# Row sums of squares in a gated delta rule kernel: from transposes and reductions to matmuls with a column of ones

## The chip, the cores and the metric

The kernel runs on one core of a Trainium2 chip. The metric is the device time of one execution in microseconds (us). TensorE (PE in the views; PEld is its weight load) multiplies, VectorE is DVE, ScalarE is ACT, GpSimd is POOL, and SyncE (SP) issues most transfers.

## The reference

Four sequences of 512 tokens with 512 features pass through a bidirectional recurrent mix with decay (twice), a gated delta rule attention with 16 query/key heads and 32 value heads of size 128, and a linear layer whose weights are set to two values. The part that the change touches is the normalisation of queries and keys, ahead of the chunked delta rule:

```python
def _rmsnorm(x, eps=EPS):
    return x * jax.lax.rsqrt(jnp.mean(x * x, axis=-1, keepdims=True) + eps)
...
q = _rmsnorm(q) * inv
k = _rmsnorm(k) * inv
```

Here q and k have come out of a projection, a causal convolution over four tokens and a silu. What is needed of them is one sum of squares over the 128 features, for each token.

## The kernel before, in words

There are three phases: the first mix with its gates, the attention, and the second mix's product with the linear layer. All data is f32; the projections and the triangular inversion use a rounded f32 format (fp32r) that TensorE takes in one record, where an f32 matmul is two records.

The attention phase loops over 64 iterations, 16 groups (one query/key head with its two value heads) times four sequences, and two more to drain. It is a software pipeline of three stages: iteration i works on item l = i (query/key projection, convolution, decay matrices), on m = i - 1 (value and z projections, inversion of the triangular matrix in eleven products) and on n = i - 2 (the recurrence over four chunks of 128 tokens, norm, output projection). Each engine runs a `body` of 20 slots (k = 0 to 19) whose order is written out by hand, and the engines are held together by counting semaphores. So the place of an operation in an engine's body decides what it waits behind.

Features lie along the partitions: `qkT2[p]` holds keys in half 0 and queries in half 1, 128 features by 512 tokens each, and p alternates between iterations. A sum over features is thus a sum over partitions, and the kernel before gets at it as follows.

- Keys: `key_products` (slot 9 of TensorE) multiplies each chunk of keys with itself into bank x0 and with the queries into bank rc. The diagonal of the first product holds the sums. `key_sums` on VectorE (slot 10) multiplies bank x0 by the identity into `sq` and reduces over the free axis.
- Queries: `query_tokens` (slot 10 of TensorE) transposes the four chunks into bank x1, `query_squares` on ScalarE (slot 10) squares them from there into `sq`, and `query_sums` on VectorE (slot 12) reduces.
- `small` on VectorE (slot 12) adds the epsilon terms, and gives `sk_ready`, for which POOL (irk), ScalarE (`exp_small`) and TensorE (output block 1, which reuses bank x1) wait.

Around this place TensorE's order is: in slot 9 product 0 of both heads, half of the z projection, `key_products` (which waits for `ktok_ready`); in slot 10 product 1, `query_tokens`, `heads_t` (transposes of the normed heads, which wait for `vtok_ready`); in slot 11 product 2 and the other half of z projection 1; then products and output blocks in turn. A product waits until the one before it was copied out of its bank, by ScalarE (`slot`, `lower`, `pinv` copies, line 999) or added by VectorE (`finish_product`). ScalarE's order is: silu of the keys and the eight activations of `copy_ktok` and silu of z in slot 8; the copies of product 0 and the four activations of `copy_vtok` in slot 9; the copies of product 1 and `query_squares` in slot 10; later `exp_decay` and `exp_small`. VectorE's order is `heads` (slot 10), a scan of the second mix in two of four iterations, `key_sums`, `gate_heads` (slot 11, waits for `heads_t`), `query_sums`, `small`.

`sq` is the same buffer as `cacc`, in which the convolutions accumulate. `ones` is a column of ones, 128x1.

Of the kernel before, what the change touches and what calls it, by code (L numbers as in the profile page):

```python
# [7 lines left out]
ALU = mybir.AluOpType  # L8
# [3 lines left out]
P = 128  # L12
# [5 lines left out]
CH = 128  # L18
# [12 lines left out]
def sl(i, n):  # L31
    return bass.ds(i * n, n)
# [443 lines left out]
def attention_phase(nc, ctx, t):  # L476

    with ExitStack() as c:
# [6 lines left out]
        def sem(name):  # L485
# [40 lines left out]
              ("gct", "gneg", "bct", "edd", "cneg", "oss", "rarg", "rstd")}  # L526

        sm2 = [{n: sb(f"{n}{i}", [P, NCH, HPG]) for n in ("egp", "egn", "edec", "egl", "cpos")} for i in range(2)]
        sums = sb("sums", [P, 2, NCH])
        skt = sb("skt", [P, NCH])  # L530
        irk = sb("irk", [P, NCH])
        rk2 = sb("rk2", [P, NCH])
# [5 lines left out]

        names = ("xs0_in xs1_in wqk_split wv_split wz_split wqk_in wv_in wz_in wout_in gb_in v_cols_ready qk_cols_ready v_full qk_full z_full "
                 "v_tap0_ready qk_tap0_ready v_conv_done qk_conv_done v_ready qk_ready z_ready "  # L540
                 "gathered block_in_loaded block_inverted block_stored inv16_loaded qtok_full squares_ready sk_ready exps_ready irk_ready ktok_full ktok_ready kk_full kq_products_full vtok_full "
                 "vtok_ready gneg_ready masked decay_ready b_ready lower_ready "
                 "kq_full w_ready oq_ready u_full u_ready os_full s_ready o_ready ss_ready rarg_ready "
                 "rstd_ready h_ready ht_full ht_ready op_full op_ready attn_ready "
# [116 lines left out]
        def _(pe):  # L661
# [60 lines left out]
                    ins = mm(rc[:, sl(h, HD)], attn2[p][:, h, ch, :], uvec[:, h, :], start=True, stop=True)  # L722
                ins.then_inc(S["os_full"], 1)

            def query_tokens(l, m, p):

                if m is not None:
                    W("z_ready", 2 * m + 1)
                for ch in range(NCH):
                    ins = nc.tensor.transpose(x1[:, sl(ch, HD)], qkT2[p][:, 1, sl(ch, CH)], ident[:, :])  # L730
                ins.then_inc(S["qtok_full"], 1)

            def key_products(l, m, p):
                W("qk_ready", 2 * l + 2)
# [81 lines left out]
            def body(l, m, n, b):  # L816


                L, A, B, p = l is not None, m is not None, n is not None, b % 2

                def hop(f, ch):
                    if B:
                        f(n, p, ch)

                def proj(kind, i, *ks):
                    if (L if kind == "qk" else A):
                        for k in ks:
                            proj_quarter(kind, i, k, m, n, l, p if kind == "qk" else 1 - p)

                def out(j, h):  # L830
                    if B:
                        out_half(n, m, l, j, h)

                proj("v", 0, 0, 1)
                if A:
                    W("attn_ready", 2 * m + 2)
                hop(hop_u, 0)
                proj("v", 0, 2, 3)
                hop(hop_os, 0)
                proj("v", 1, 0)  # L840
                hop(hop_kq, 1)
                proj("v", 1, 1)
                hop(hop_u, 1)
                proj("v", 1, 2, 3)
                hop(hop_os, 1)
                proj("qk", 0, 0)
                hop(hop_kq, 2)
                proj("qk", 0, 1)
                hop(hop_u, 2)
                proj("qk", 0, 2, 3)  # L850
                hop(hop_os, 2)
                proj("qk", 1, 0)
                hop(hop_kq, 3)
                proj("qk", 1, 1)
                hop(hop_u, 3)
                proj("qk", 1, 2, 3)
                hop(hop_os, 3)
                proj("z", 0, 0, 1)
                if A:
                    key_tokens(m, n, 1 - p)  # L860
                proj("z", 0, 2, 3)
                if A:
                    value_tokens(m, n)
                for k in range(FIRST, SLOTS):
                    if A:
                        for h in range(HPG):
                            product(m, n, k - FIRST, h, 1 - p)
                    if k == 9:
                        proj("z", 1, 0, 1)
                        if L:  # L870
                            key_products(l, m, p)
                    elif k == 10:
                        if L:
                            query_tokens(l, m, p)
                        if B:
                            heads_t(n, m)
                    elif k == 11:
                        proj("z", 1, 2, 3)
                    elif k == 12:
                        out(0, 0)  # L880
                    elif k == 13:
                        out(0, 1)
                    elif k == 14:
                        out(1, 0)
                    elif k == 15:
                        out(1, 1)
                    elif k == 16:
                        out(2, 0)
                        out(2, 1)
                    elif k == 17:  # L890
                        out(3, 0)
                    elif k == 18:
                        out(3, 1)
# [5 lines left out]
        def _(act):  # L899
# [31 lines left out]
                    ins = a(junk[:, :], oraw[:, ch, h, :], ACT.Square, accum_out=sm["oss"][:, ch, h:h + 1])  # L931
                ins.then_inc(S["ss_ready"], 1)

            def query_squares(l):
                W("qtok_full", l + 1)
                a(sq[:, 0, :], x1[:, :], ACT.Square).then_inc(S["squares_ready"], 1)

            def exp_decay(l):
                W("gneg_ready", l + 1)
# [48 lines left out]
            def body(l, m, n, b):  # L988
# [4 lines left out]
                for k in range(SLOTS):  # L993
# [19 lines left out]
                    if L:  # L1013
# [7 lines left out]
                            silu("qk", l, 0, qkT2[p][:, 1, :])  # L1021
                        elif k == 8:
                            silu("qk", l, 1, qkT2[p][:, 0, :])
                        elif k == 10:
                            query_squares(l)
                        elif k == 12:
                            exp_decay(l)
                        elif k == 13:
# [25 lines left out]
        def _(dve):  # L1054
# [60 lines left out]
                v.scalar_tensor_tensor(out=sm["rarg"][:, :, :], in0=sm["oss"][:, :, :], scalar=1.0 / HD,  # L1115
                                       in1=qe[p][:, :].unsqueeze(2).to_broadcast([P, NCH, HPG]), op0=ALU.mult, op1=ALU.add).then_inc(S["rarg_ready"], 1)

            def key_sums(l):

                work = sq[:, 1, :].rearrange("p (c s) -> p c s", s=CH)  # L1120
                W("kk_full", l + 1)
                v.tensor_tensor(work, x0[:, :].rearrange("p (c s) -> p c s", s=CH), ident[:, :].unsqueeze(1).to_broadcast([P, NCH, CH]), ALU.mult)
                dve.drain()
                v.tensor_reduce(sums[:, 0, :], work, AX.X, ALU.add)

            def query_sums(l):

                W("squares_ready", l + 1)
                v.tensor_reduce(sums[:, 1, :], sq[:, 0, :].rearrange("p (c s) -> p c s", s=CH), AX.X, ALU.add)

            def small(m, p):

                dve.drain()
                W("masked", 2 * m + 2)
                v.tensor_scalar(skt[:, :], sums[:, 0, :], HD * EPS, None, ALU.add)
                v.tensor_scalar(qe[p][:, :], sums[:, 1, :], HD * EPS, HD * EPS * HD * EPS, ALU.mult, ALU.add)
                v.tensor_tensor(sm["edd"][:, :, :], glast[:, :, :],
                                sm["gct"][:, :, :], ALU.subtract).then_inc(S["sk_ready"], 1)
                g, b = m // BATCH, m % BATCH
# [78 lines left out]
            def body(l, m, n, b):  # L1218
# [6 lines left out]
                for k in range(SLOTS):  # L1225
# [27 lines left out]
                    if L:  # L1253
# [7 lines left out]
                            conv_tap("qk", l, 1, 2)  # L1261
                        elif k == 8:
                            conv_tap("qk", l, 1, 3)
                        elif k == 10:
                            if b == 1:
                                mix_backward(*mix_unit(l))
                            elif b == 2:
                                mix_forward(*mix_unit(l))
                            key_sums(l)
                        elif k == 12:  # L1270
                            query_sums(l)
                            small(l, p)
                        elif k == 13:
                            b_matrix(l, 0, p)
# [3 lines left out]
                            attention_weights(l, 0, p)  # L1278
                        elif k == 17:
                            attention_weights(l, 1, p)  # L1280
                    if B and k in (15, 16, 17):
                        add_out(n, {15: 0, 16: 1, 17: 2}[k])

# [306 lines left out]
```

## Time and profile before

| what | value |
|---|---|
| median of 3 runs | 3567.91 us (3564.91 to 3568.44) |
| profiled execution, its own time | 3568.44 us |
| its span, first to last instruction | 3566.7 us |
| mean granted TensorE clock | 0.986 |
| TensorE busy | 3243.9 us, 91% |
| VectorE busy | 2580.4 us, 72% |
| ScalarE busy | 1987.0 us, 56% |
| GpSimd busy | 1592.8 us, 45% |

The page and its views come from one execution, recorded by the hardware profiler. A row names line, engine, operation, output<-inputs, shape and count. The end of a matmul's record is modelled and matmuls overlap, so the pace of a stream is read from the starts of its records, not from their durations. A wait is put down to the engine that released it last.

### The profile page before, as it was taken

How to read it: one execution, taken by the hardware profiler on the slowest of the kernel's cores; microseconds unless marked ns; L12 is line 12 of the kernel's file. 1: busy time of each engine (PE TensorE's matmuls, PEld its weight loads, DVE VectorE, ACT ScalarE, POOL GpSimd, SP SyncE). 2: the span in 40 equal slices, each digit the busy share in tenths (PEclk: the TensorE clock that was granted, in tenths of full speed). 3: DMA queues.
4: the chain of work that ended last, by engine and by line, in shares of the span. 5: the costliest groups of instructions: out<-in, count | busy, mean ns of one | idle time of the engine just before them, and what ended most of it. 6: DMA issues, size and time to landing. Idle time of an engine off the chain costs nothing. (4 is left out here: it accounts for less than half of the span.)

```text
span 3566.7 us, 57349 instructions
## 1 busy us (share of the span) xinstructions
PE 3243.9 (91%) x18210; PEld 2520.5 (71%) x18210; DVE 2580.4 (72%) x5351; ACT 1987.0 (56%) x4826; POOL 1592.8 (45%) x2825
## 2 busy tenths in 40 slices
PE   0259999999999999999999999999999999999977
PEld 0247777777777777777777777777777777777753
DVE  7747777777777777777777777777777777777743
ACT  6735556555655556555655556555655556555631
POOL 7643534454453534454453534444453535444310
PEclk9989999999999999999999999999999999999988
DMA  3312222222222222222222222222222222222102
GB/s 118 118 55 72 83 79 80 57 80 78 68 62 81 83 80 74 63 80 78 68 63 81 83 78 72 66 80 78 68 63 81 83 77 70 70 80 78 38 8 106
DMA packets 295389, 265.68 MB, mean 74 GB/s; under 512 B 221584, under 2 KB 250384, under 8 KB 285840
## 3 DMA queue, kind: packets, MB, share of 16 engines
q1 hardware_dynamic: 286160, 131.99, 15.2%
q10 hardware_dynamic: 8928, 130.03, 9.9%
q8 instruction: 146, 2.39, 0.3%
q14 instruction: 155, 1.27, 0.1%
HBM read 232.30 MB, written 29.62 MB: 73 GB/s over the span
## 5 line engine op out<-in xcount | busy, mean ns | idle before, releaser
L689 PE MATMUL x<-xs,w_high 128*128 128x512 f32 x3072 | 1053.8, 424 | 23.5 <-POOL w_low L1338 12.8
L922 ACT ACTIVATE uvec<-rb,cpos 128x128 f32<-128x128 f32 x512 | 160.0, 364 | 870.1 <-PE rb L709 870.1
L689 PE MATMUL x<-xs,w_low 128*128 128x512 f32 x1536 | 608.6, 396 | 0.0
L689 PEld LDWEIGHTS x<-xs,w_high 128*128 128x128 f32 x3072 | 525.9, 191 | 87.4 <-POOL w_low L1338 13.2
L999 ACT ACTIVATE slot<-lane 128x512 fp32r<-128x512 f32 x640 | 356.3, 628 | 252.6 <-PE lane L813 252.6
L1321 POOL TENSOR_TENSOR block_step<-block_in 64x14 f32<-64x14 f32 (+6 forms) x896 | 229.9, 257 | 337.2 <-DMA block_in<-blocks_dram 215.8
L1378 POOL TENSOR_TENSOR rstd<-rarg,powers 128x8 f32<-128x8 f32 x64 | 106.0, 1656 | 534.9 <-DVE rarg L1115 534.9
L689 PEld LDWEIGHTS x<-xs,w_low 128*128 128x128 f32 x1536 | 289.7, 189 | 66.4
L813 PEld LDWEIGHTS lane<-pinv,slot 128*128 128x128 f32 x1536 | 200.3, 192 | 190.0 <-ACT slot L999 98.3
L1297 POOL TENSOR_TENSOR lower<-bt,offdiag 128x512 fp32r<-128x512 f32 x128 | 170.9, 1336 | 321.1 <-DVE bt L1171 321.1
L1078 DVE SCALAR_TENSOR_TENSOR cacc<-x,cwv,cacc 128x511 f32<-128x511 f32 (+2 forms) x384 | 281.7, 747 | 38.8 <-ACT cacc L909 4.1
L1078 DVE SCALAR_TENSOR_TENSOR cacc<-x,cwqk,cacc 128x511 f32<-128x511 f32 (+2 forms) x384 | 281.2, 746 | 27.6 <-ACT cacc L909 6.4
L1323 POOL TENSOR_TENSOR block_in<-block_in,block_step 64x14 f32<-64x14 f32 (+6 forms) x896 | 236.8, 264 | 131.1 <-issue 5.9
L813 PE MATMUL lane<-pinv,slot 128*128 128x128 f32 x1536 | 246.2, 299 | 50.9 <-ACT slot L999 46.6
L778 PE MATMUL x<-vT,w_out 128*128 128x512 f32 x512 | 278.4, 627 | 0.9 <-DVE vT L1159 0.9
L1104 DVE SCALAR_TENSOR_TENSOR wvec<-ra,egn,vtok 128x128 f32<-128x128 f32 x384 | 117.0, 346 | 174.0 <-PE ra L698 174.0
L1390 POOL TENSOR_TENSOR irk<-skt,powers 128x4 f32<-128x4 f32 x64 | 65.2, 1019 | 389.9 <-PE x L689 389.7
L1171 DVE SCALAR_TENSOR_TENSOR bt<-cacc,cneg,gb 128x128 f32<-128x128 f32 x512 | 210.5, 473 | 5.6 <-ACT gb L945 0.9
L931 ACT ACTIVATE junk<-oraw 128x128 f32<-128x128 f32 x512 | 159.0, 311 | 39.9 <-DVE oraw L1098 1.1
L1153 DVE TENSOR_TENSOR oraw<-oraw,rstd 128x1024 f32<-128x1024 f32 x64 | 129.0, 2015 | 61.2 <-POOL rstd L1378 61.2
L1311 POOL TENSOR_TENSOR gb<-gb,causal 128x512 f32<-128x512 f32 x128 | 164.3, 1283 | 18.5
L1187 DVE TENSOR_TENSOR pinv<-lane,pinv 128x512 fp32r<-128x512 f32 x256 | 163.4, 676 | 2.9 <-PE lane L813 2.9
(230 smaller groups left out, 7398.1 us busy)
## 6 DMA issues: line engine op xcount, KB each, us to landing
xs<-mix_dram ACTq DMA_DIRECT2D x62, 2048.0 KB, 7.8
gb<-cum_dram SPq DMA_DIRECT2D x128, 256.0 KB, 4.4
w_in<-in_w_qkvz SPq DMA_DIRECT2D x48, 512.0 KB, 4.1
w_out<-in_w_out SPq DMA_DIRECT2D x16, 512.0 KB, 4.3
blocks_dram<-bt SPq DMA_DIRECT2D x512, 8.0 KB, 1.5
inverse_dram<-block_out SPq DMA_DIRECT2D x64, 128.0 KB, 2.2
inv<-inverse_dram SPq DMA_DIRECT2D x512, 16.0 KB, 1.8
xacc<-in_x SPq DMA_DIRECT2D x4, 1024.0 KB, 11.2
```

The lines of the kernel that those rows point to most:

```text
L689: ins = mm(PROJ_BANK[kind][i][:, :], w, x, start=(k == 0 and j == 0), stop=(k == KC - 1 and j == 2))
L778: ins = mm(OUT_BANK[j][:, :], w_out[:, h, sl(j, P)], hT[:, h, :], start=(h == 0), stop=(h == HPG - 1))
L813: ins = mm(lane[h][:, sl(ch, CH)], a, b, start=True, stop=True)
L922: ins = a(uvec[:, h, :], rb[:, sl(h, HD)], ACT.Copy, scale=sm2[p]["cpos"][:, ch, h:h + 1])
L999: a(DEST[job][:, h, :, :].rearrange("p c s -> p (c s)"), lane[h][:, :], ACT.Copy).then_inc(copied[h], 1)
L1078: ins = v.scalar_tensor_tensor(out=cacc[:, i, j:SEQ], in0=PROJ_BANK[kind][i][:, 0:SEQ - j], scalar=weights[:, i, 3 - j:4 - j], in1=cacc[:, ...
L1171: ins = v.scalar_tensor_tensor(out=pair[p][:, h, ch, :], in0=kks[:, ch, :], scalar=sm["cneg"][:, ch, h:h + 1], in1=decay[:, h, ch, :], op0 ...
L1187: ins = v.tensor_tensor(pinv[:, h, :, :], made, pinv[:, h, :, :], ALU.add)
L1297: ins = g.tensor_tensor(lower[:, h, :, :], pair[p][:, h, :, :], t["offdiag"][:, :].unsqueeze(1).to_broadcast([P, NCH, CH]), ALU.mult)
L1311: g.tensor_tensor(x, x, t["causal"][:, :].unsqueeze(1).to_broadcast([P, NCH, CH]), ALU.add).then_inc(S["masked"], 1)
L1321: g.tensor_tensor(step, block_in[:, 0:i, i:i + 1].to_broadcast(shape), block_in[:, i:i + 1, i + 1:BLK].to_broadcast(shape), ALU.mult)
L1323: g.tensor_tensor(block_in[:, 0:i, i + 1:BLK], block_in[:, 0:i, i + 1:BLK], step, ALU.add)
```

## The change

- The four query transposes, the square of the transposed queries, the product of bank x0 with the identity and both reductions are taken out, with the buffer `sums`.
- `squares_qk` on ScalarE, in slot 9 between the copies of product 0 and `copy_vtok`, squares both halves of `qkT2[p]` (128x1024) into `sq`, after a drain.
- `key_sums` on TensorE, in the place of `query_tokens`, waits for it and makes eight f32 matmuls: 128x128 squares stationary, the 128x1 column of ones moving, each into one column of bank x1.
- `small` waits for these and reads the sums from bank x1.
- The calls of the mix scans on VectorE stand outside the `elif` chain now, still in slot 10.

```diff
--- before.py
+++ after.py
@@ -526,7 +526,6 @@
               ("gct", "gneg", "bct", "edd", "cneg", "oss", "rarg", "rstd")}
 
         sm2 = [{n: sb(f"{n}{i}", [P, NCH, HPG]) for n in ("egp", "egn", "edec", "egl", "cpos")} for i in range(2)]
-        sums = sb("sums", [P, 2, NCH])
         skt = sb("skt", [P, NCH])
         irk = sb("irk", [P, NCH])
         rk2 = sb("rk2", [P, NCH])
@@ -538,7 +537,7 @@
 
         names = ("xs0_in xs1_in wqk_split wv_split wz_split wqk_in wv_in wz_in wout_in gb_in v_cols_ready qk_cols_ready v_full qk_full z_full "
                  "v_tap0_ready qk_tap0_ready v_conv_done qk_conv_done v_ready qk_ready z_ready "
-                 "gathered block_in_loaded block_inverted block_stored inv16_loaded qtok_full squares_ready sk_ready exps_ready irk_ready ktok_full ktok_ready kk_full kq_products_full vtok_full "
+                 "gathered block_in_loaded block_inverted block_stored inv16_loaded sq_ready sums_full sk_ready exps_ready irk_ready ktok_full ktok_ready kk_full kq_products_full vtok_full "
                  "vtok_ready gneg_ready masked decay_ready b_ready lower_ready "
                  "kq_full w_ready oq_ready u_full u_ready os_full s_ready o_ready ss_ready rarg_ready "
                  "rstd_ready h_ready ht_full ht_ready op_full op_ready attn_ready "
@@ -722,13 +721,15 @@
                     ins = mm(rc[:, sl(h, HD)], attn2[p][:, h, ch, :], uvec[:, h, :], start=True, stop=True)
                 ins.then_inc(S["os_full"], 1)
 
-            def query_tokens(l, m, p):
-
+            def key_sums(l, m):
+
+                W("sq_ready", l + 1)
                 if m is not None:
                     W("z_ready", 2 * m + 1)
-                for ch in range(NCH):
-                    ins = nc.tensor.transpose(x1[:, sl(ch, HD)], qkT2[p][:, 1, sl(ch, CH)], ident[:, :])
-                ins.then_inc(S["qtok_full"], 1)
+                for i in range(2):
+                    for ch in range(NCH):
+                        ins = mm(x1[:, 4 * i + ch:4 * i + ch + 1], sq[:, i, sl(ch, CH)], t["ones"][:, :], start=True, stop=True)
+                ins.then_inc(S["sums_full"], 1)
 
             def key_products(l, m, p):
                 W("qk_ready", 2 * l + 2)
@@ -871,7 +872,7 @@
                             key_products(l, m, p)
                     elif k == 10:
                         if L:
-                            query_tokens(l, m, p)
+                            key_sums(l, m)
                         if B:
                             heads_t(n, m)
                     elif k == 11:
@@ -931,9 +932,9 @@
                     ins = a(junk[:, :], oraw[:, ch, h, :], ACT.Square, accum_out=sm["oss"][:, ch, h:h + 1])
                 ins.then_inc(S["ss_ready"], 1)
 
-            def query_squares(l):
-                W("qtok_full", l + 1)
-                a(sq[:, 0, :], x1[:, :], ACT.Square).then_inc(S["squares_ready"], 1)
+            def squares_qk(p):
+                act.drain()
+                a(sq[:, :, :].rearrange("p i s -> p (i s)"), qkT2[p][:, :, :].rearrange("p i s -> p (i s)"), ACT.Square).then_inc(S["sq_ready"], 1)
 
             def exp_decay(l):
                 W("gneg_ready", l + 1)
@@ -1021,8 +1022,8 @@
                             silu("qk", l, 0, qkT2[p][:, 1, :])
                         elif k == 8:
                             silu("qk", l, 1, qkT2[p][:, 0, :])
-                        elif k == 10:
-                            query_squares(l)
+                        elif k == 9:
+                            squares_qk(p)
                         elif k == 12:
                             exp_decay(l)
                         elif k == 13:
@@ -1115,25 +1116,13 @@
                 v.scalar_tensor_tensor(out=sm["rarg"][:, :, :], in0=sm["oss"][:, :, :], scalar=1.0 / HD,
                                        in1=qe[p][:, :].unsqueeze(2).to_broadcast([P, NCH, HPG]), op0=ALU.mult, op1=ALU.add).then_inc(S["rarg_ready"], 1)
 
-            def key_sums(l):
-
-                work = sq[:, 1, :].rearrange("p (c s) -> p c s", s=CH)
-                W("kk_full", l + 1)
-                v.tensor_tensor(work, x0[:, :].rearrange("p (c s) -> p c s", s=CH), ident[:, :].unsqueeze(1).to_broadcast([P, NCH, CH]), ALU.mult)
+            def small(m, p):
+
                 dve.drain()
-                v.tensor_reduce(sums[:, 0, :], work, AX.X, ALU.add)
-
-            def query_sums(l):
-
-                W("squares_ready", l + 1)
-                v.tensor_reduce(sums[:, 1, :], sq[:, 0, :].rearrange("p (c s) -> p c s", s=CH), AX.X, ALU.add)
-
-            def small(m, p):
-
-                dve.drain()
+                W("sums_full", m + 1)
                 W("masked", 2 * m + 2)
-                v.tensor_scalar(skt[:, :], sums[:, 0, :], HD * EPS, None, ALU.add)
-                v.tensor_scalar(qe[p][:, :], sums[:, 1, :], HD * EPS, HD * EPS * HD * EPS, ALU.mult, ALU.add)
+                v.tensor_scalar(skt[:, :], x1[:, 0:4], HD * EPS, None, ALU.add)
+                v.tensor_scalar(qe[p][:, :], x1[:, 4:8], HD * EPS, HD * EPS * HD * EPS, ALU.mult, ALU.add)
                 v.tensor_tensor(sm["edd"][:, :, :], glast[:, :, :],
                                 sm["gct"][:, :, :], ALU.subtract).then_inc(S["sk_ready"], 1)
                 g, b = m // BATCH, m % BATCH
@@ -1261,14 +1250,7 @@
                             conv_tap("qk", l, 1, 2)
                         elif k == 8:
                             conv_tap("qk", l, 1, 3)
-                        elif k == 10:
-                            if b == 1:
-                                mix_backward(*mix_unit(l))
-                            elif b == 2:
-                                mix_forward(*mix_unit(l))
-                            key_sums(l)
                         elif k == 12:
-                            query_sums(l)
                             small(l, p)
                         elif k == 13:
                             b_matrix(l, 0, p)
@@ -1278,6 +1260,11 @@
                             attention_weights(l, 0, p)
                         elif k == 17:
                             attention_weights(l, 1, p)
+                    if L and k == 10:
+                        if b == 1:
+                            mix_backward(*mix_unit(l))
+                        elif b == 2:
+                            mix_forward(*mix_unit(l))
                     if B and k in (15, 16, 17):
                         add_out(n, {15: 0, 16: 1, 17: 2}[k])
```

## Rows read from the trace of the kernel before

**Rows 1.** The page, part 1: busy time of each engine, share of the span.

```profile
PE 3243.9 (91%) x18210; PEld 2520.5 (71%) x18210; DVE 2580.4 (72%) x5351; ACT 1987.0 (56%) x4826; POOL 1592.8 (45%) x2825
```

**Rows 2.** Windows: the attention loop; busy us (instructions), granted clock, DMA share, GB/s.

```profile
218.00:3376.00 3158.00, 3050.02 (x17454) 2388.40 (x17453) 2339.97 (x5028) 1800.91 (x4562) 1437.61 (x2674) 0.99 0.26 73
```

**Rows 3.** Instructions of line 730: duration in ns, first and last start in us.

```profile
L730 PE MATMUL x<-ident,qkT x256: 272/273/298, 218.0 to 3376.2; 128*128 128x128 f32 x128
```

**Rows 4.** Waits of TensorE, 218 to 3376 us: total us, times, longest us.

```profile
PE lane L813 <- ACT slot L999: 45.8, 62, 1.8
PE x L739 <- ACT ktok L976: 34.4, 62, 0.8
```

**Rows 5.** Timeline of TensorE: start us, us, instructions, [idle before].

```profile
1715.88 1.13 PE L739 MATMUL x<-qkT 128*128 128x128 f32 x8 [0.53 <-ACT ktok L976]
1716.85 1.06 PE L739 MATMUL rc<-qkT 128*128 128x128 f32 x8
1717.66 1.09 PE L813 MATMUL lane<-lower,inv 128*128 128x128 f32 x8
1718.59 0.63 PE L730 MATMUL x<-ident,qkT 128*128 128x128 f32 x4
1719.05 0.60 PE L767 MATMUL ra<-ident,oraw 128*128 128x128 f32 x4
1719.49 0.60 PE L767 MATMUL rb<-ident,oraw 128*128 128x128 f32 x4
1719.84 1.09 PE L813 MATMUL lane<-slot 128*128 128x128 f32 x8
```

**Rows 6.** Timeline of TensorE: wide matmuls of the loop and the last phase.

```profile
1720.77 0.68 PE L689 MATMUL x<-xs,w_high 128*128 128x512 f32 x2
...
1722.20 1.00 PE L813 MATMUL lane<-slot 128*128 128x128 f32 x8
...
3508.13 55.20 PE L1500 MATMUL fb<-base,bwT 128*128 128x512 f32 x128 [0.69 <-ACT bwT L1456]
```

**Rows 7.** Timeline of TensorE in the first phase.

```profile
66.66 7.06 PE L463 MATMUL gate<-wba,mixed 128*128 128x64 f32 x32 [66.66 <-DVE mixed L388]
...
195.76 3.60 PE L472 MATMUL gate<-ident,gcol 128*32 128x128 f32 x16 [0.79 <-DVE gcol L449]
```

**Rows 8.** Instructions of line 463: duration in ns, first and last start in us.

```profile
L463 PE MATMUL gate<-wba,mixed x128: 421/421/477, 66.7 to 174.5; 128*128 128x64 f32 x128
```

**Rows 9.** Timeline of ScalarE.

```profile
1715.58 0.65 ACT L917 ACTIVATE gate_z<-x 128x512 f32<-128x512 f32 x1
1716.06 1.14 ACT L999 ACTIVATE slot<-lane 128x512 fp32r<-128x512 f32 x2
1717.01 0.92 ACT L985 ACTIVATE vtok<-ra,irk 128x256 f32<-128x256 f32 x2
1717.72 0.94 ACT L985 ACTIVATE vtok<-rb,irk 128x256 f32<-128x256 f32 x2
1718.44 1.20 ACT L999 ACTIVATE slot<-lane 128x512 fp32r<-128x512 f32 x2
...
1722.40 0.60 ACT L917 ACTIVATE gate_z<-x 128x512 f32<-128x512 f32 x1 [0.79 <-PE x L689]
```

**Rows 10.** Groups of instructions: busy us, mean ns, idle before; ScalarE.

```profile
L950 ACT ACTIVATE mix_e<-mix_e 128x1024 f32<-128x1024 f32 x16 | 16.8, 1050 | 0.0
```

**Rows 11.** The same view, VectorE.

```profile
L1124 DVE TENSOR_REDUCE sums<-cacc 128x4 f32<-128x512 f32 x64 | 43.9, 686 | 4.7
L1122 DVE TENSOR_TENSOR cacc<-x,ident 128x512 f32<-128x512 f32 x64 | 43.7, 683 | 26.1 <-PE x L739 26.1
...
L1129 DVE TENSOR_REDUCE sums<-cacc 128x4 f32<-128x512 f32 x64 | 43.3, 677 | 2.5 <-ACT cacc L936 2.5
```

**Rows 12.** Timeline of VectorE.

```profile
1721.77 0.17 DVE L1135 TENSOR_SCALAR skt<-sums 128x4 f32<-128x4 f32 x1
...
1724.67 0.69 DVE L1185 TENSOR_TENSOR pinv<-lane,inv 128x512 fp32r<-128x512 f32 x1 [1.67 <-PE lane L813]
```

## The prediction

> **What bounds the kernel now.** I read the page first. TensorE is busy 91% of the span [rows 1]. That is an average over three phases, so I read the attention loop alone: between the first and the last query transposes, 218 to 3376 us, TensorE is busy 3050.0 of 3158 us at a granted clock of 0.99, VectorE 2340.0 and ScalarE 1800.9 [rows 2]. The first and the last of the 256 query transposes start at 218.0 and 3376.2 us, 63 iterations apart [rows 3], so an iteration is 50.1 us and TensorE is idle (3158 - 3050)/63 = 1.7 us of it. The waits name nearly all of that which is not start-up: 34.4 us for ktok and 45.8 us for a slot copy, both from ScalarE [rows 4], 0.55 and 0.73 us an iteration. The rest of the loop is TensorE working through a written order. So the reader is to see that a microsecond added to or taken from TensorE's order in each iteration counts nearly whole, 63 times, and that work taken off VectorE counts only if TensorE waits for it. VectorE is no releaser of a wait of any size in that list.
>
> **What the change does to TensorE.** It takes out four transposes of an iteration, from the slot ahead of the head transposes. Three such groups follow each other at 1718.59, 1719.05 and 1719.49 us [rows 5]: 0.46 and 0.44, so four cost 0.44 us.
>
> It adds eight f32 matmuls, each with 128x128 squares stationary and one column of ones moving. An f32 matmul is two records: the eight of `key_products` stand as x8 and x8, from 1715.88 to 1717.66 us [rows 5]. So the addition is 16 pairs of weight load and matmul. No row has one moving column; what does a pair cost then? Four readings bear on it.
> - The 16 pairs of `key_products`, 128 columns each, take 1717.66 - 1715.88 = 1.78 us, 0.111 each [rows 5].
> - The products in the rounded format go at the same pace: 8 pairs in 1718.59 - 1717.66 = 0.93 us, 0.116 each [rows 5]. Yet 512 columns of that format cost only 1722.20 - 1720.77 = 1.43 us for the six pairs of a half projection, 0.238 each [rows 6]. Four times the columns for twice the time: at 128 columns something other than columns sets the pace.
> - In f32 the time looks proportional: 128 pairs of 512 columns in 55.2 us, with the last one's 0.6 taken off, are 0.43 each [rows 6], 3.9 times the 0.111 of 128 columns. This alone would let one column cost nothing.
> - Below 128 columns there is one row: 32 pairs with 64 columns in 7.06 us; with the last one's 0.42 taken off, 6.64/31 = 0.214 each [rows 7]. Beside it stand 16 pairs with 128 columns, but only 32 stationary columns: (3.60 - 0.42)/15 = 0.212 each [rows 7]. Half the columns saved nothing, where the stationary tile had its full 128. A 64-column record lasts 0.421 us there [rows 8], where one of 128 columns lasts 0.273 in the loop at a granted clock of 0.99 [rows 2, 3], so I read the early stretch as TensorE at its lower level, 1.2 GHz. At 2.4 GHz, 0.214 is 0.107.
>
> The value consistent with all four is a pace set by the larger of two things, the moving columns and the load of 128 f32 columns of weights, and the load is 0.107 to 0.112 us. I take 0.111: 16 x 0.111 = 1.78 us. From above, the row as it stands, 0.214, gives 3.42 us; from below, proportionality gives nearly 0. I take the first because the 64-column row is the nearest to one column.
>
> TensorE's order grows by 1.78 - 0.44 = 1.34 us an iteration. For the 63 iterations between, that is +84.4 us; the first iteration, in which TensorE mostly waits, I count at nothing (its sums take longer than its transposes did, but the Square and a reduction that followed the transposes fall away).
>
> On TensorE's price the Trainium skill (TensorE: Matmul & The Clock Gate, section Back-to-back issue gap) speaks against mine: start to start never falls below some 25 ns however small N is, and 1 to 64 columns are put at that floor. By it 16 pairs would be an estimated 0.4 us, no more than the transposes. Its own section adds that a stream of loads and matmuls is slower than the isolated gap, and the 64-column row here, 0.214 us, is far from it. What that floor would do is rival C.
>
> **ScalarE.** Each iteration loses a Square of 512 columns and gets one of 1024, earlier: after the two copies at 1716.06 and ahead of `copy_vtok`. Neighbouring 512-column activations start 0.48 us apart (1715.58 to 1716.06) [rows 9], and mix_e's 128x1024 takes 1.05 [rows 10]. The drain holds the square until the copies end, 1716.06 + 1.14 = 1717.20; it ends at about 1718.3. TensorE asks for it at 1718.55 to 1718.59, after its product [rows 5]. The cover is those products, and the margin 0.25 us; I cost the new wait at nothing. From above, a square that takes the 1.20 us of the two copies at 1718.44 [rows 9], and a hand-over longer than the margin, put it late by 0.1 to 0.3 us; I take the 0.3 as the bound, 19 us. Behind the square stands vtok: its four activations start at 1717.01 and end at 1718.66 [rows 9], now 0.19 us later by the drain and 0.95 by the square (twice 0.48): 1719.1 for head 0 and 1719.8 for head 1. Behind vtok stand the copies of the second product, from 1718.44 to 1719.64, now to 1720.8. The head transposes wait for vtok, but TensorE gets to them at 1718.59 + 1.78 = 1720.4, and to the product behind them at 1719.84 + 1.34 = 1721.2. So both are hidden, by the new matmuls themselves: were these free, ScalarE would be late instead. With vtok of head 1 at 1719.8 and its transposes 0.44, and head 0's copy ready 1.14 us later than its 1719.15, the product at 1719.84 would begin at 1720.3. I keep 0.45 us for that case.
>
> The next wait of ScalarE, 0.79 us ahead of gate_z at 1722.40, is for TensorE's second z projection [rows 9]. From there its copies, the exps and the slot copy for which TensorE waits 0.73 us follow from a TensorE event, so this chain moves along with the longer order and its wait is not used up. The ktok wait lies ahead of the change, behind the convolution. I count neither as absorbing anything.
>
> **VectorE and the rest.** VectorE loses a multiply of 0.683 and reductions of 0.686 and 0.677 us [rows 11], 2.05 us an iteration, 131 us in all. Only `small` and what follows it could use them: it starts at 1721.77 [rows 12], behind the two `gate_heads`, which wait for the head transposes, and the second reduction. It moves back by TensorE's 1.34 us and forward by that reduction's 0.68, to about 1722.4. Its `sk_ready` is wanted by TensorE ahead of out block 1, by POOL's irk and by ScalarE's exps, all later than that. I cost this at nothing; the cover is the 1.7 us that VectorE now idles ahead of its next pinv addition at 1724.67 [rows 12]. If it were gone, 0.6 us late would be seen. The move of the two mix scans leaves them where they were in VectorE's order. No DMA and no queue changes.
>
> **Sum.** The profiled execution took 3568.44 us, its span is 3566.7, and it is the slowest of three with median 3567.91. 3568.4 + 84.4 = 3652.8, say 3653 us, 2.4% longer; against the median the difference is the same 84.
>
> **The rivals.**
> - A2, the load is slower still or the square is late: the 0.3 us of the square gives 3653 + 19 = 3672; a pair at 0.214 gives (3.42 - 0.44) x 63 = +188, 3756.
> - B, columns do count down to a base. The line through 0.116 (128) and 0.238 (512) in rounded format meets one column at 0.075: 16 x 0.075 = 1.2, +0.76 x 63 = +48 us, 3616. For it: the two rows. Against it: 64 columns cost no less than 128.
> - C, pairs nearly free, and ScalarE becomes the bound, late with vtok and the next copies: +0.45 x 63 = +28, 3597. For it: f32's proportional rows, and the 1.14 us that vtok moves.
> - D, the opposite side: pairs priced by their columns, with ScalarE's shift not felt. TensorE's order is then 0.44 us shorter, -28 us, 3541. It decides from 0.44/16 = 0.027 us a pair. Against it is the 64-column row, at four times that at the higher level, and C's timing.
> - E, the waits absorb it. If the slot wait and the ktok wait (1.28 us) both shrink, 1.34 - 1.28 leaves +4 us, 3572; with the slot wait alone, 0.61 x 63 = +38, 3607. For it: they are TensorE's only idle time. Against it: both hang on events of TensorE's own, or lie ahead of the change.
>
> **How the numbers follow.** My forecast 0.78, A2 0.05, B 0.07, C 0.03, D 0.02, E 0.05 (0.02 whole, 0.03 in part). The predicted time is 3653. My forecast's own bounds are 0.107 a pair without the drain (3568 + 1.27 x 63 = 3648) and the late square (3672). The range reaches down towards B, to 3622, and up to 3672: left out are A2's high end, C, D, E and most of B, some 0.18. A change under 0.2%, 7 us, can't be told from none. Faster is D, 0.02, and I give it 0.03; the same is E whole, 0.02; slower is the rest, 0.95.
>
> **What would show it.** In the changed profile the 16 pairs of the sums should stand 1.7 to 1.8 us from first to last start, without a wait for the square ahead of them; the interval between iterations should be 51.5 us; TensorE's waits should still be ktok and slot at 0.55 and 0.73 us; VectorE's busy time should be some 130 us less, with its idle time for TensorE up. The forecast is wrong if a pair costs under 0.09 us or over 0.13, if the head transposes wait for vtok, or if the slot wait shrinks by the time that was added.

## The result, and the profile after

| | before | after |
|---|---|---|
| median, 4 runs each | 3567.10 us (3564.91 to 3568.44) | 3673.78 us (3671.62 to 3674.81) |
| profiled execution | 3568.44 us | 3675.09 us |
| its span | 3566.7 us | 3673.2 us |
| mean granted TensorE clock | 0.986 | 0.980 |

The ratio is 1.0299, 95% interval 1.0281 to 1.0317: the change costs 107 us. The prediction said 3653 us, 3622 to 3672. The direction and most of the size were right. The time lies above the range, by 2 us: the sum had 84 of the 107 us, and nearly all of the other 22 have a cause that the prediction did not have. The page, part 1, and then from part 2 the clock row:

```profile
PE 3349.1 (91%) x18978; PEld 2623.9 (71%) x18978; DVE 2456.2 (67%) x5159; ACT 2027.6 (55%) x4826; POOL 1597.0 (43%) x2825
...
PEclk9979999999999999999999999999999999999988
```

TensorE has 768 instructions more than in [rows 1] (16 pairs for 4, in 64 iterations) and 105 us more of busy time; VectorE has 124 us less, and it bought nothing. TensorE's share stayed at 91%, because the span grew with it: the share alone would say that nothing happened. The waits of TensorE in the loop, 218 to 3480 us (total, times, longest), answer to [rows 4]:

```profile
PE lane L814 <- ACT slot L1000: 46.0, 62, 1.4
PE x L740 <- ACT ktok L977: 34.6, 62, 0.6
```

They were 45.8 and 34.4. Nothing was absorbed and no wait of any size was added, so what grew is the time that TensorE itself works. The timeline of TensorE at the place of [rows 5], in an ordinary iteration:

```profile
1715.23 1.13 PE L740 MATMUL x<-qkT 128*128 128x128 f32 x8 [0.56 <-ACT ktok L977]
1716.20 1.06 PE L740 MATMUL rc<-qkT 128*128 128x128 f32 x8
1717.01 1.09 PE L814 MATMUL lane<-lower,inv 128*128 128x128 f32 x8
1717.94 1.89 PE L731 MATMUL x<-ones,cacc 128*128 128x1 f32 x16
1719.69 0.63 PE L768 MATMUL ra<-ident,oraw 128*128 128x128 f32 x4
1720.16 0.60 PE L768 MATMUL rb<-ident,oraw 128*128 128x128 f32 x4
1720.52 1.09 PE L814 MATMUL lane<-slot 128*128 128x128 f32 x8
1721.44 0.68 PE L688 MATMUL x<-xs,w_high 128*128 128x512 f32 x2
```

The 16 one-column pairs take 1719.69 - 1717.94 = 1.75 us, 0.11 each, as long as those with 128 columns above them. There is no wait ahead of them, and none ahead of the head transposes. ScalarE at the same place, answering to [rows 9]:

```profile
1715.41 1.14 ACT L1000 ACTIVATE slot<-lane 128x512 fp32r<-128x512 f32 x2
1716.63 1.06 ACT L937 ACTIVATE cacc<-qkT 128x1024 f32<-128x1024 f32 x1
1717.60 0.82 ACT L986 ACTIVATE vtok<-ra,irk 128x256 f32<-128x256 f32 x2
1718.31 0.84 ACT L986 ACTIVATE vtok<-rb,irk 128x256 f32<-128x256 f32 x2
```

The square ends at 1717.69, 0.25 us ahead of the first sum, and vtok ends at 1719.15, ahead of the transposes at 1719.69.

I measured the interval between iterations from the start of the first query transpose before, and of the first one-column matmul after. Its median is 50.19 us before and 51.52 after: +1.34 us. But 12 of the 63 intervals after are 53.0 to 53.4 us, and before there is none like that. This is how one of the 12 looks, a timeline of TensorE in the changed kernel:

```profile
1042.49 1.09 PE L814 MATMUL lane<-lower,inv 128*128 128x128 f32 x8
1043.42 1.89 PE L731 MATMUL x<-ones,cacc 128*128 128x1 f32 x16
1045.17 0.64 PE L768 MATMUL ra<-ident,oraw 128*128 128x128 f32 x4
1045.65 0.60 PE L768 MATMUL rb<-ident,oraw 128*128 128x128 f32 x4
1046.00 1.16 PE L814 MATMUL lane<-slot 128*128 128x128 f32 x8
1046.96 1.16 PE L688 MATMUL x<-xs,w_high 128*128 128x512 f32 x2
1047.92 0.63 PE L688 MATMUL x<-xs,w_low 128*128 128x512 f32 x1
1048.35 1.05 PE L688 MATMUL x<-xs,w_high 128*128 128x512 f32 x2
1049.20 0.63 PE L688 MATMUL x<-xs,w_low 128*128 128x512 f32 x1
1049.62 1.33 PE L814 MATMUL lane<-slot 128*128 128x128 f32 x8
```

Up to 1046.96 it is the iteration above. Then the six pairs of the half projection take 1049.62 - 1046.96 = 2.66 us, where in [rows 6] they take 1.43, and nothing waits. The windows view has the reason; the columns are TensorE's busy time, the granted clock, the DMA share and GB/s, and the second window is an ordinary stretch:

```profile
1046.90:1050.30 3.40, 3.40 (x12) 0.50 0.13 46
1095.00:1098.40 3.40, 3.40 (x33) 1.00 0.02 5
1357.50:1360.90 3.40, 3.40 (x12) 0.50 0.01 2
1668.10:1671.50 3.40, 3.40 (x13) 0.50 0.26 91
```

The granted clock is at half, 1.2 instead of 2.4 GHz, for 3.4 us. Between 300 and 3400 us there are twelve such stretches in the changed kernel and none in the one before. Each begins 0.7 to 1.9 us after the last one-column matmul of an iteration has started. TensorE did not idle ahead of them either; here is the window ahead of the first one shown, with the busy time of TensorE, its weight loads, VectorE, ScalarE and GpSimd, then clock and DMA:

```profile
1043.50:1046.90 3.40, 3.40 (x33) 3.40 (x33) 1.05 (x2) 2.33 (x7) 0.41 (x1) 1.00 0.39 113
```

The twelve long intervals are 1.6 us over the median on average, 19 us together. The 63 intervals as a whole grew from 3157.8 to 3261.5 us, by 103.7: 63 x 1.34 = 84 and these 19. The other 3 us of the 107 lie ahead of the first sums and behind the last.

### The profile page after: what moved, and what is told of

It reads as the page before. It is cut to its first block and busy times, and to the rows that moved or that the text cites. A ratio compares the mean times of both kernels' runs of the same rounds, so it can differ in the third digit from the quotient of the medians.

```text
span 3673.2 us, 58820 instructions
## 1 busy us (share of the span) xinstructions
PE 3349.1 (91%) x18978; PEld 2623.9 (71%) x18978; DVE 2456.2 (67%) x5159; ACT 2027.6 (55%) x4826; POOL 1597.0 (43%) x2825
## 5 line engine op out<-in xcount | busy, mean ns | idle before, releaser
L1148 DVE SCALAR_TENSOR_TENSOR vT<-ra,normw,gate_z 128x512 f32<-128x512 f32 x64 | 48.1, 751 | 235.4 <-PE ra L768 235.4
L1174 DVE TENSOR_TENSOR pinv<-lane,inv 128x512 fp32r<-128x512 f32 x128 | 82.6, 686 | 161.3 <-PE lane L814 161.3
```

## The experiments

The theory after the result has two parts: the pairs are paced by their weight loads, 0.11 us each, which is 84 us; and nearly all of the other 22 us are the clock, which falls because the long stretch of one-column matmuls gives TensorE's array hardly anything to do. The rivals: for the clock, that loads in a row bring it down, or simply more work in all; for the pairs, that part of the 1.34 us is something else.

A caution on the times: what stands behind the last sums took 183 to 193 us in the profiled executions, with 34 to 61 us of it at half clock (191 and 61 in the kernel before, 185 and 34 in wide16). Two totals can differ by up to 10 us for that alone, so the intervals of the loop are the better measure.

**wide64, wide16: more columns in the same pairs.** The edit of wide64; wide16 has 16 in place of 64.

```diff
-ins = mm(x1[:, 4 * i + ch:4 * i + ch + 1], sq[:, i, sl(ch, CH)], t["ones"][:, :], start=True, stop=True)
+ins = mm(x1[:, sl(4 * i + ch, 64)], sq[:, i, sl(ch, CH)], t["ones"][:, :].to_broadcast([P, 64]), start=True, stop=True)
...
-v.tensor_scalar(skt[:, :], x1[:, 0:4], HD * EPS, None, ALU.add)
+v.tensor_scalar(skt[:, :], x1[:, 0:256:64], HD * EPS, None, ALU.add)
```

> The changed kernel with 64 columns of ones moving instead of one (the column repeated), so each sum is written 64 times over; the result is read from every 64th column. The theory: a pair of weight load and matmul is paced by the load of 128 f32 columns, 0.111 us, whatever moves up to 64 columns, so the quiet iteration stays at 51.5 us; and the 22 us beyond the sum of the prediction are twelve stretches of 3.4 us at half the granted clock, which follow the one-column matmuls because hardly anything moves in them. With 64 columns these stretches go: 3567 + 84 = 3651 us, granted clock 1.00 through the loop. Rival one: loads in a row bring the clock down, however many columns move: 3673 us, the stretches stay. Rival two: columns count from a base (0.075 us at one column, 0.095 at 64): 16 x 0.02 x 63 = 20 us more than the changed kernel, 3694 us.

> The same with 16 columns. The theory: quiet iteration 51.5 us again, and fewer halved stretches than twelve, or none: 3651 to 3673 us. Rival one (loads alone bring the clock down): 3673. Rival two (columns count): 16 x 0.005 x 63 = 5 us more than the changed kernel, 3679.

wide64 took 3652.33 us, ratio to the kernel before 1.0237 (1.0222 to 1.0253), wide16 3652.06 us, 1.0240 (1.0223 to 1.0257). Both have the median interval at 51.52 us. In wide16 not one interval has the extra 1.5 us; wide64 has one of 53.1, the second, at the start of the loop, where every kernel here, the one before too, has 40 us or more at half clock between 200 and 300 us. From 300 us on neither has a stretch at half clock. Timeline of TensorE in wide64, then the windows from 330 to 3440 us of wide64 and of wide16:

```profile
1708.73 1.95 PE L731 MATMUL x<-ones,cacc 128*128 128x64 f32 x16
1710.52 0.61 PE L768 MATMUL ra<-ident,oraw 128*128 128x128 f32 x4
```

```profile
330.00:3440.00 3110.00, 3025.63 (x17611) 1.00 0.25 72
330.00:3440.00 3110.00, 3025.40 (x17614) 1.00 0.26 72
```

Sixty-four times the columns, 1.79 us instead of 1.75, and the kernel is 21 us faster than with one column; the 63 intervals take 3244.3 us (wide16: 3242.6), where the changed kernel has 3261.5. The same loads stand in the same row, so loads in a row don't bring the clock down; nor do columns count from a base.

**split: the same one-column matmuls in two stretches.**

```diff
-                for i in range(2):
-                    for ch in range(NCH):
-                        ins = mm(x1[:, 4 * i + ch:4 * i + ch + 1], sq[:, i, sl(ch, CH)], t["ones"][:, :], start=True, stop=True)
+                for ch in range(NCH):
+                    mm(x1[:, ch:ch + 1], sq[:, 0, sl(ch, CH)], t["ones"][:, :], start=True, stop=True)
+
+            def query_sums(l):
+                for ch in range(NCH):
+                    ins = mm(x1[:, 4 + ch:5 + ch], sq[:, 1, sl(ch, CH)], t["ones"][:, :], start=True, stop=True)
...
                     elif k == 11:
                         proj("z", 1, 2, 3)
+                        if L:
+                            query_sums(l)
```

> The changed kernel with the four matmuls of the queries' sums moved behind the second half of z projection 1, so that the one-column matmuls stand in two stretches of 0.9 us instead of one of 1.8. The same instructions run. The theory: iteration 51.5 us, and fewer or no halved stretches: 3651 to 3660 us. The rival, that the lost clock comes from the sum of the work and not from the stretch: 3673 us.

3648.62 us, ratio 1.0231 (1.0215 to 1.0246). The median interval is 51.57 us, and no long one is among them but the second, 53.0, as in wide64. The timeline of TensorE shows the two halves, 0.86 and 0.81 us; the window has the clock:

```profile
1709.71 1.00 PE L730 MATMUL x<-ones,cacc 128*128 128x1 f32 x8
1710.57 0.63 PE L771 MATMUL ra<-ident,oraw 128*128 128x128 f32 x4
...
1713.89 0.95 PE L734 MATMUL x<-ones,cacc 128*128 128x1 f32 x8
1714.70 1.09 PE L817 MATMUL lane<-slot 128*128 128x128 f32 x8
```

```profile
330.00:3440.00 3110.00, 3023.93 (x17599) 1.00 0.25 72
```

The work is the changed kernel's, instruction for instruction; only its grouping differs, and 25 us are gone. Between the profiled executions the difference is 22 us, 15 in the loop (the 63 intervals take 3246.9 us) and 6 behind it. So it is the unbroken stretch that costs the clock, and not the amount of work.

**twice: a stretch twice as long.**

```diff
-                for i in range(2):
+                for i in (0, 1, 0, 1):
```

> The changed kernel with the eight sums computed twice over, 32 one-column pairs in a row. The theory: a quiet iteration is 51.5 + 16 x 0.111 = 53.3 us, and halved stretches in more iterations: 3567 + 197 = 3764 us at least with the twelve stretches 3785, and up to 3870 if each iteration has one. The rival without a clock effect of the stretch: 3673 + 112 = 3785 us with twelve stretches as before.

3886.51 us, ratio 1.0895 (1.0878 to 1.0911), 213 us above the changed kernel; 16 x 0.111 x 63 = 112 of them are pairs. The median interval is 54.93 us, which is 51.5 + 1.8 and 1.6 more; it is no longer one iteration in five that pays the clock but nearly each, and 11 of the 63 (56.4 to 56.6 us) pay for twice the time. Timeline of TensorE, then two windows with the granted clock:

```profile
1042.04 3.68 PE L731 MATMUL x<-ones,cacc 128*128 128x1 f32 x32
1045.58 0.63 PE L768 MATMUL ra<-ident,oraw 128*128 128x128 f32 x4
```

```profile
1046.50:1049.90 3.40, 3.40 (x14) 0.50 0.00 0
...
1210.30:1217.10 6.80, 6.80 (x28) 0.50 0.00 0
```

The theory's upper end, 3870, is 16 us short, for it had one stretch of 3.4 us in each iteration and none of 6.8.

**one_pair: TensorE's cover for ScalarE taken away.** This kernel leaves out seven of the eight matmuls; the remaining one moves 8 columns.

```diff
-                for i in range(2):
-                    for ch in range(NCH):
-                        ins = mm(x1[:, 4 * i + ch:4 * i + ch + 1], sq[:, i, sl(ch, CH)], t["ones"][:, :], start=True, stop=True)
+                ins = mm(x1[:, 0:8], sq[:, 1, sl(3, CH)], t["ones"][:, :].to_broadcast([P, 8]), start=True, stop=True)
```

> The changed kernel with one matmul for the sums instead of eight; the other sums are left out, so the output is wrong in scale. It asks what ScalarE's earlier square costs when TensorE's long stretch does not cover it. The prediction held that ScalarE is then late with vtok and the next copies: iteration 50.18 + 0.45 = 50.6 us, 3567 + 28 = 3595 us, with a wait of TensorE for vtok ahead of the head transposes. The rival, that ScalarE's order is covered anyway: TensorE's order is 0.44 - 0.22 = 0.22 us shorter than before, 49.96 us, 3553 us.

3605.29 us, ratio 1.0111 (1.0096 to 1.0127), interval 50.77 us: slower than before by 0.58 an iteration, though TensorE's order is 0.2 us shorter. The wait is where it was expected, for vtok. Timeline of TensorE, then of ScalarE:

```profile
1023.79 0.34 PE L729 MATMUL x<-ones,cacc 128*128 128x8 f32 x2
1024.42 0.63 PE L766 MATMUL ra<-ident,oraw 128*128 128x128 f32 x4 [0.29 <-ACT vtok L984]
1025.06 0.66 PE L766 MATMUL rb<-ident,oraw 128*128 128x128 f32 x4
1025.55 1.15 PE L812 MATMUL lane<-slot 128*128 128x128 f32 x8
1026.54 0.67 PE L688 MATMUL x<-xs,w_high 128*128 128x512 f32 x2
```

```profile
1022.49 1.06 ACT L935 ACTIVATE cacc<-qkT 128x1024 f32<-128x1024 f32 x1
1023.46 0.82 ACT L984 ACTIVATE vtok<-ra,irk 128x256 f32<-128x256 f32 x2
1024.17 0.84 ACT L984 ACTIVATE vtok<-rb,irk 128x256 f32<-128x256 f32 x2
1024.88 1.10 ACT L998 ACTIVATE slot<-lane 128x512 fp32r<-128x512 f32 x2
```

From the sums to the projection it is 1026.54 - 1023.79 = 2.75 us, and 1720.77 - 1718.59 = 2.18 in [rows 5, 6]. The next transposes follow vtok's second half and the product follows the copies, each only as ScalarE delivers. So even matmuls for nothing would have made this change a slower kernel, by about 1%.

**sums_bf16: both sums from bf16 squares.** It leaves out precision: the squares are rounded to bf16 ahead of the sum.

```diff
-a(sq[:, :, :]..., qkT2[p][:, :, :]..., ACT.Square).then_inc(S["sq_ready"], 1)
+for i in range(2):
+    ins = a(sq[:, i, 0:SEQ // 2].bitcast(mybir.dt.bfloat16), qkT2[p][:, i, :], ACT.Square)
+ins.then_inc(S["sq_ready"], 1)
...
+ins = mm(x1[:, sl(4 * i + ch, 64)], sq[:, i, 0:SEQ // 2].bitcast(mybir.dt.bfloat16)[:, sl(ch, CH)], onesb[:, :].to_broadcast([P, 64]), start=True, stop=True)
```

> The changed kernel with the squares written as bf16 (two Squares of 512) and 64 bf16 ones moving: eight pairs instead of sixteen, and weights of two bytes. What is left out is the precision of the squares. If a pair costs 0.111 us as in f32: TensorE's order is 0.89 - 0.44 = +0.45 us, 3595 us. If two-byte weights load in half the time: 8 x 0.055 = 0.44, TensorE's order as before, and ScalarE's shift of vtok decides: up to +0.45 us, 3567 to 3595 us, with a wait ahead of the head transposes. The trace tells the two apart by the starts of the pairs. No halved clock stretch in the loop in either.

3606.74 us, ratio 1.0114 (1.0100 to 1.0128). The timeline of TensorE:

```profile
1025.65 0.42 PE L732 MATMUL x<-onesb,cacc 128*128 128x64 bf16 x8
1026.36 0.63 PE L769 MATMUL ra<-ident,oraw 128*128 128x128 f32 x4 [0.29 <-ACT vtok L989]
```

With a record's 0.19 us taken off, (0.42 - 0.19)/7 = 0.03 us a pair: neither 0.111 nor 0.055, but less than both. The time is one_pair's, for the same reason, and lies above the 3595 that was to be its upper end. Squares and ones are both bf16 here, so this run alone doesn't say which of the two made the pair cheap; that 1, 16, 64 and 128 columns cost the same in f32 speaks for the loads.

**queries_f32, queries_bf16: a version that leaves ScalarE and the keys alone.** Both start from the kernel before. The matmuls stand in slot 11, the Square in its old place. The edit of queries_bf16; queries_f32 has the squares and the ones in f32.

```diff
+                W("squares_ready", l + 1)
                 for ch in range(NCH):
-                    ins = nc.tensor.transpose(x1[:, sl(ch, HD)], qkT2[p][:, 1, sl(ch, CH)], ident[:, :])
+                    ins = mm(x1[:, sl(ch, 64)], sq[:, 0, 0:SEQ // 2].bitcast(mybir.dt.bfloat16)[:, sl(ch, CH)], t["ones"][:, :].bitcast(mybir.dt.bfloat16)[:, 1:2].to_broadcast([P, 64]), start=True, stop=True)
...
-                        if L:
-                            query_tokens(l, m, p)
                         if B:
                             heads_t(n, m)
                     elif k == 11:
                         proj("z", 1, 2, 3)
+                        if L:
+                            query_tokens(l, m, p)
...
-                W("qtok_full", l + 1)
-                a(sq[:, 0, :], x1[:, :], ACT.Square).then_inc(S["squares_ready"], 1)
+                act.drain()
+                a(sq[:, 0, 0:SEQ // 2].bitcast(mybir.dt.bfloat16), qkT2[l % 2][:, 1, :], ACT.Square).then_inc(S["squares_ready"], 1)
...
-                v.tensor_reduce(sums[:, 1, :], sq[:, 0, :].rearrange("p (c s) -> p c s", s=CH), AX.X, ALU.add)
...
-                v.tensor_scalar(qe[p][:, :], sums[:, 1, :], HD * EPS, HD * EPS * HD * EPS, ALU.mult, ALU.add)
+                v.tensor_scalar(qe[p][:, :], x1[:, 0:256:64], HD * EPS, HD * EPS * HD * EPS, ALU.mult, ALU.add)
```

> The kernel before with the queries alone summed by matmuls (f32, 64 columns of ones), behind the second half of z projection 1, their Square at its old place on ScalarE but from the queries themselves; the keys' sums stay with VectorE. 8 pairs for 4 transposes. The theory of the load-paced pair: 0.89 - 0.44 = +0.45 us an iteration, 3567 + 28 = 3595 us, half-way from before to the changed kernel's 51.5 less what ScalarE cannot disturb here. The rival, that much of the 1.34 us came from the removal of cover or from waits: under 3580 us.

> The same with bf16 squares and 64 bf16 ones: four pairs for four transposes, one Square of 512 on ScalarE as before, one reduction less on VectorE. If a bf16 pair costs 0.055 us: TensorE's order is 0.22 us shorter, 3567 - 14 = 3553 us. If it costs 0.111 us: 3567 us, no difference. No halved stretch in the loop.

queries_f32 took 3593.87 us, ratio 1.0075 (1.0061 to 1.0089), median interval 50.57: +0.38 us, where eight pairs less four transposes were to give 0.45. queries_bf16 took 3549.44 us, ratio 0.9954 (0.9942 to 0.9967), interval 49.89, 0.30 us less than before. It is the one variant that is faster than the kernel before, by 0.5%; its squares are rounded to bf16, where the kernel before keeps them in f32. The timelines of TensorE, first of queries_f32:

```profile
1026.24 1.00 PE L731 MATMUL x<-ones,cacc 128*128 128x64 f32 x8
1027.05 1.09 PE L814 MATMUL lane<-slot 128*128 128x128 f32 x8
```

and of queries_bf16:

```profile
1015.25 0.29 PE L731 MATMUL x<-ones,cacc 128*128 128x64 bf16 x4
1015.38 1.09 PE L814 MATMUL lane<-slot 128*128 128x128 f32 x8
```

0.81 us for eight f32 pairs, 0.13 for four bf16 pairs: a product follows them in the same bank order, and so 0.44 - 0.13 = 0.31 is the gain, as the interval has it. In f32, 0.81 - 0.44 = 0.37 is the loss, and the interval has 0.38: the 0.45 had priced the eight pairs at 0.89. The ktok and slot waits are in both what they were in [rows 4].

## Why the prediction was wrong, point by point

- *"a microsecond added to or taken from TensorE's order in each iteration counts nearly whole"*: right, as long as the clock stays. The interval moved with that order by +1.34 us in wide64 and wide16, +1.38 in split, +0.38 in queries_f32 and -0.30 in queries_bf16. In one_pair and sums_bf16 a wait stood in its place, and in twice the clock fell as well.
- *The pair of load and one column, 0.111 us, from the row with 64 columns*: right. 1.75 us for 16; 64, 16 and 1 columns have the same interval, 51.52 us. One reading on the way to it stood on less than it seemed: that row was taken for TensorE at its lower level from the length of its records, 0.421 us, while the windows view has 1.00 for that stretch, as it has until the first change of clock in the trace, past 200 us. The run wide64 bears the reading out: its 64-column records last 0.275 us at 1.00. Order +1.34 us an iteration forecast, +1.34 measured. The f32 pairs took 0.11 us and the bf16 pairs 0.03. The figure of the Trainium skill that was weighed against the forecast (TensorE: Matmul & The Clock Gate, Back-to-back issue gap: a floor of some 25 ns for 1 to 64 columns) is far below the first and near the second.
- *The square hidden by 0.25 us*: right, 0.25. *vtok and the copies hidden by the new matmuls*: right, and shown by one_pair. Its price without that cover, 0.45 us, was too low: 0.58 in one_pair, whose TensorE order is still 0.2 us from free. Rival C would have been some 3605 us and not 3597.
- *VectorE's 2.05 us buy nothing*: right. It is busy for 124 us less, and its wait ahead of `gate_heads` for the head transposes went from 56.5 to 235.4 us in all.
- *No wait absorbs anything* (rival E): right, 46.0 and 34.6 us against 45.8 and 34.4.
- *"Sum ... 3568.4 + 84.4 = 3652.8"*: here it failed. The sum took each microsecond of TensorE at the clock of [rows 2], as if the change could not touch that, and so put the clock's term at nothing without a reason. The prediction lists what one-column matmuls cost while they run, and never what they do to the clock for what comes next. No rival, and no end of the range, had the loss of the granted clock: A2, the only one above the forecast, was a late square or a slower pair. That term is 12 stretches of 3.4 us at half speed, 19 us, nearly a fifth of the whole effect. In wide16 and wide64, where it is gone, the 63 intervals are 84.8 and 86.5 us longer than before, against the 84.4 of the sum. That their totals, 3652 us, meet the sum's 3652.8 within 1 us is in part luck, as the time behind the loop varies by more.

Why does one iteration in five pay and not the others? Between two equal iterations it is the moment that decides, by the trace. All changes of the granted clock in a trace lie on one even beat, to within 0.01 us, in the kernel before too. Between 300 and 3400 us the changed kernel has 60 stretches of one-column matmuls. In twelve the last matmul starts 0.75 to 1.88 us ahead of a beat, and these are the twelve that the clock falls behind; in the other 48 it starts 1.93 us or more ahead of one, or less than 0.1, and behind none of these does it fall. In wide64 20 of 60 stretches stand in that same place, in wide16 19, and the clock does not fall. No run moved the stretch in time and nothing else, so this is read from the traces and not tested. What stays open is where the borders lie: between 1 and 16 columns, and between a stretch of 0.86 us and one of 1.75.

The clock fell here while the windows view has TensorE busy for 3.40 of 3.40 us, in the stretch itself and ahead of it, and with 16 columns in the same instructions it did not fall. The Trainium skill (TensorE: Matmul & The Clock Gate, HAM oscillation — how this bites in real kernels) tells of another way to the same loss: a clock that falls when TensorE sits idle between groups of matmuls, behind a wait for a transfer. No such wait stands here.

## What to carry to other kernels

Where TensorE is the bound, count a matmul with f32 weights of 128x128 as two records of 0.11 us each, however few columns it moves; taking work off an engine with slack, as VectorE was here, does not pay for them. If one-column matmuls must stand there in a row, give them more columns (16 and 64 cost no more here) or spread them: an unbroken run of them can halve the clock of the wide matmuls behind it. And look at the granted clock of the loop by itself: the mean over the span moved only from 0.986 to 0.980. And before an activation is put ahead of others in an engine's order, find which later wait covers it: here it was the very matmuls that the change added.

## What the runs showed of the hardware that was not expected

- Between 300 us and the end of the loop, sixteen one-column f32 pairs in a row, 1.75 us, were followed by 3.4 us at half the granted clock in 12 iterations; 16 pairs of 16 or 64 columns, or two stretches of 0.86 and 0.81 us, in none; 32 pairs in a row, 3.5 us, in nearly all.
- The changes of the granted clock lie on one even beat, and in the changed kernel the twelve stretches of one-column matmuls whose last one starts 0.75 to 1.88 us ahead of a beat were all followed by half the clock, the 48 that stand elsewhere never.
- A pair with bf16 weights of 128x128 and 64 columns took 0.03 us, with f32 weights 0.11: f32 costs two pairs for one, and each takes 3.7 times as long.
